# The order of VectorE's work inside an attention batch: maxima four a slot from slot 3, layer norm in two slots, router and head turns one slot later

## The diff under test

The maxima start in slot 3 with four units a slot (before: slot 5, five a slot), so they still end with slot 13; their turn moves from slot 14 to 15, and its second ScalarE step goes behind the last head group's copy. The layer norm's statistics stay in slot 2, and its normalisation moves to slot 3. Turning tokens, queries, keys, splits, the router's steps (but for its statistics and normalisation) and the turns of heads all move one slot later.

```diff
-        SPLIT_SLOTS = (8, 9, 10)
-        NORM_SLOT, XT_SLOT, Q_SLOT, K_SLOT = 2, 6, 7, 8
+        SPLIT_SLOTS = (9, 10, 11)
+        NORM_SLOT, XT_SLOT, Q_SLOT, K_SLOT = 2, 7, 8, 9
+        TURN_SLOTS = (6, 10, 14)
...
-        FIRST_SLOT, PER_SLOT = 5, 5
+        FIRST_SLOT, PER_SLOT = 3, 4
...
-        MAXIMA_SLOT = 14
+        MAXIMA_SLOT = 15
...
                         if h == 0:
                             way.inv_std(act, b - 1)
-                        if h == 2:
+                        if h == 3:
                             way.turned_out(act, b - 1)
                     if nxt and h == MAXIMA_SLOT:
                         first_part(b + 1)
-                    if nxt and h == MAXIMA_SLOT + 1:
-                        second_part(b + 1)
                 group_out(b, NH // 4 - 1)
+                if nxt:
+                    second_part(b + 1)
...
-                    if h % 4 == 1 and h > 1:
-                        group(b, h // 4 - 1)
+                    if h in TURN_SLOTS:
+                        group(b, TURN_SLOTS.index(h))
                     if more and h == NORM_SLOT:
-                        norm(b + 2)
+                        norm_stats(b + 2)
+                    if more and h == NORM_SLOT + 1:
+                        normalize(b + 2)
...
-                        if h == 3:
+                        if h == 4:
                             way.choose(dve, b - 1)
-                        if h == 4:
+                        if h == 5:
                             way.place(dve, b - 1, 1 - par)
...
-                        if h == 1:
+                        if h == 2:
...
                             way.turn(pe, b - 1, 1 - par)
-                        if h == 2:
+                        if h == 3:
                             way.logits(pe, b - 1)
-                        if h == 4:
+                        if h == 5:
                             way.count(pe, b - 1)
-                    if h % 4 == 1 and h > 1:
-                        turn_heads(b, h // 4 - 1, more)
+                    if h in TURN_SLOTS:
+                        turn_heads(b, TURN_SLOTS.index(h), more)
```

## The computation

```python
scores = jnp.einsum('bhqd,bhkd->bhqk', q, k) / scale
scores = jnp.where(causal[None, None], -jnp.inf, scores)
attn = jax.nn.softmax(scores, axis=-1)
out = jnp.einsum('bhqk,bhkd->bhqd', attn, v)
...
x = x + attention(layernorm(x))
logits = layernorm(x) @ router_w
top_vals, top_idx = jax.lax.top_k(logits, K)
```

## The kernel as it stood

| | before |
|---|---|
| time, median of three runs (lowest to highest) | 2659.23 us (2651.91 to 2659.82) |
| profiled execution: time, span | 2651.9 us, 2650.4 us |
| granted TensorE clock over the span | 0.870 |
| TensorE, VectorE, ScalarE busy over the span | 2019.3, 1326.6, 853.5 us |
| one batch, 292 to 384 us: TensorE, VectorE, ScalarE busy | 75.08, 50.17, 35.97 us |
| the same batch: granted TensorE clock | 0.94 |

### Its profile

The page is one execution under the profiler, slowest core; times in us unless marked ns, Lnnn a source line. Parts: engine busy times, 40 slices in busy tenths (PEclk is TensorE's granted clock), DMA queues, the critical chain, the costliest instruction groups (busy, mean ns, idle before and its releaser), DMA issues. The chain is left out here.

```text
span 2650.4 us, 29521 instructions
## 1 busy us (share of the span) xinstructions
PE 2019.3 (76%) x8480; PEld 1100.0 (42%) x8481; DVE 1326.6 (50%) x2188; ACT 853.5 (32%) x1617; POOL 633.6 (24%) x661
## 2 busy tenths in 40 slices
PE   3788868888881999999555777777776379999950
PEld 1344434544541566666321333323332246666630
DVE  4556545455522111111268999999999411111123
ACT  1234433433340222222243444543452122222210
POOL 0001101101111111111276144234432211111136
PEclk9698988988995999999766977987888589999985
DMA  4503430430402511111211000000000161111115
GB/s 146 106 26 64 89 69 21 89 71 20 88 18 90 178 47 44 46 42 47 62 50 46 0 17 16 0 16 16 16 0 16 59 217 44 46 46 44 47 62 150
DMA packets 77055, 150.36 MB, mean 57 GB/s; under 512 B 14465, under 2 KB 48065, under 8 KB 73793
## 3 DMA queue, kind: packets, MB, share of 16 engines
q1 hardware_dynamic: 50848, 77.85, 11.9%
q0 software_dynamic: 26112, 71.34, 8.4%
HBM read 93.17 MB, written 55.57 MB: 56 GB/s over the span
## 5 line engine op out<-in xcount | busy, mean ns | idle before, releaser
L1764 PE MATMUL ma_yp<-ma_hC,cf 128*128 128x512 f32 x512 | 328.4, 776 | 176.7 <-DVE ma_hC L1649 175.9
L1163 DVE TENSOR_TENSOR f_hid<-f_gate,f_up_p 128x512 f32<-128x512 f32 x144 | 99.1, 688 | 517.3 <-PE f_up_p L1208 517.3
L1639 DVE TENSOR_TENSOR_SCAN ma_hs<-ma_dA,ma_dBx 128x1024 f32<-128x1024 f32 x128 | 306.8, 2397 | 28.1 <-ACT ma_dA L1575 28.1
L1203 PE MATMUL f_gate_p<-f_w,f_exT 128*128 x576 | 274.9, 600 | 1.9 <-ACT f_exT L1137 1.3
L1226 PE MATMUL f_out_p<-f_w,f_hT 128*128 x1152 | 272.7, 380 | 1.5 <-ACT f_hT L1145 1.5
L371 ACT ACTIVATE probs<-sc 128x384 f32<-128x384 f32 (+1 forms) x384 | 185.5, 529 | 266.1 <-PE sc L615 263.9
L1208 PE MATMUL f_up_p<-f_w,f_exT 128*128 x576 | 270.7, 592 | 0.0
L440 DVE TENSOR_REDUCE rowmax<-mx 128x1 f32<-128x384 f32 (+3 forms) x352 | 211.7, 639 | 87.6 <-PE mx L584 83.9
L1764 PEld LDWEIGHTS ma_yp<-ma_hC,cf 128*128 128x128 f32 x512 | 109.4, 232 | 328.8 <-DVE ma_hC L1649 233.2
L1226 PEld LDWEIGHTS f_out_p<-f_w,f_hT 128*128 128x128 f32 x1152 | 208.1, 191 | 24.9 <-issue 2.9
L1123 POOL DMA_DIRECT2D expert_rows_out<-f_yo x136 | 74.1, 545 | 551.6 <-DVE f_yo L1158 538.5
(11 more groups left out here) (201 smaller groups left out, 2680.9 us busy)
## 6 DMA issues: line engine op xcount, KB each, us to landing
f_w<-in_w_dram SPq DMA_DIRECT2D x48, 512.0 KB, 4.7
f_xin<-expert_rows_in POOLq DMA_DIRECT2D x144, 128.0 KB, 2.3
expert_rows_out<-f_yo POOLq DMA_DIRECT2D x144, 128.0 KB, 2.0
qk_parts<-parts SPq DMA_DIRECT2D x8, 1536.0 KB, 6.5
QS<-qk_parts SPq DMA_DIRECT2D x16, 384.0 KB, 8.8
KS<-qk_parts SPq DMA_DIRECT2D x16, 384.0 KB, 10.1
QS<-qk_parts SPq DMA_DIRECT2D x16, 256.0 KB, 10.9
KS<-qk_parts SPq DMA_DIRECT2D x16, 256.0 KB, 11.2
```

Of the source, the lines that this page charges most:

```text
L1203: last = nc.tensor.matmul(gate_p[par][:, :], xT[par][:, c, :], w1[:, e, c, :], start=c == 0, stop=c == HC - 1)
L1639: nc.vector.tensor_tensor_scan(hs[n % 2][:, :, :].rearrange(flat), dA[n % AHEAD][:, :, :].rearrange(flat), dBx[n % 2][:, :, :].rearrange(f ...
L1764: last = nc.tensor.matmul(yp[:, c, :], ident, hC[n % 2][:, c, :], start=n == 0, stop=n == NS - 1)
```

## Timing with the edit

Run time went up by 1.9%.

The changed kernel takes 2704.57 us (median of 4 runs, 2703.26 to 2712.47) against 2657.48 us before in the same comparison. It is some 47 us slower. The ratio, estimated over all runs and not from the two medians, is 1.0187, 95% interval 1.0161 to 1.0212. The profiled execution has a span of 2702.9 us and a mean granted clock of 0.866 (before: 2650.4 us, 0.870).

What follows compares the result with a forecast made beforehand. TensorE was taken as the engine to follow in the attention stage, only its waits moving. About 3 us gained a batch, mostly taken back by the reload: six batches 0 to 9 us, plus some 5 us; 2651 us, range 2635 to 2669.

Steps and rivals of the forecast that it cites:

- its waits for the maxima: TensorE's waits for VectorE's row maxima in the attention stage, 7.7 us in one batch; forecast to gain 0.5 us a batch.
- The reload of QS and KS: Each batch's reload starts 3 us later; a new TensorE wait near slot 3 of 1.5 to 3 us takes most gain back.
- The forecast slower end: About 2670 us, if the new QS and KS wait is 5 us a batch and placing stalls TensorE longer; slower 0.19.
- The router turn: TensorE's turn of normalised router tokens, one slot later; its 2.4 us wait should shrink to about 1 us.
- The filled gap at the end of a batch: The turn of the maxima moves behind the last scores, into the 1.7 us wait for exponentials: about 1 us gained.
- The loop's stall: The loop's 14.5 us stall, where the turn comes behind more work; with first and last batch some 5 us gained.
- The first and last batch: The two attention batches without the reload of QS and KS; with the loop's stall some 5 us gained.

## Afterwards

### Why the prediction was wrong

The prediction was 2651 us, some 0.3% faster; measured were 2704.57 us, 1.0187 times before. The main cause is where the change puts VectorE's three splits of queries and keys (2.3, 1.2 and 2.3 us long) in a batch. A batch is a run of 16 slots, one for each head. In most slots TensorE also makes matmuls for the row maxima of the next batch, which VectorE reduces; while VectorE is at another job, TensorE fills its two banks for them and waits. With only the splits moved from slots 9, 10 and 11 to 10, 11 and 12, the changed kernel took 2669.77 us: 34.8 of the 47 us came back. The third split alone, moved from slot 11 to 12, gave back 17.3 us (2687.28 us).

- **The step that failed: that only TensorE's waits could move, and that its waits for the maxima would shrink by 0.5 us a batch, since both long VectorE jobs, the placing of tokens for the experts and the first split, stand between maxima before and after.** For these two jobs the waits did stay about as long: 2.35 and 3.23 us before, 2.24 and 3.15 us after, in the batch that was read closely. What was left out is what TensorE has to do in the slot of each job. Even slots hold a weighing of values of 2.35 us at full clock, odd slots hold none, and a shift by one slot swaps them. Before, the third split ran beside a weighing and nobody waited; after, it sits in an odd slot and TensorE waits 2.05 us in each of five batches. In the batch that was read closely, waits for maxima rose from 7.7 to 10.8 us; over five batches from 35.6 to 53.8 us.
- **The clock was left out of the sum.** The waits behind the placing and the first split now stand right ahead of a weighing, as the new one behind the third split does. In the batch that was read closely the weighings there took 4.04, 3.69 and 4.00 us, not 2.35 us. Over five batches the same matmuls were busy 405.48 us, not 383.06 us, so 22.4 of 40.8 us more are clock; the weighings behind the third split took 8.2 us of that and those behind the placing 7.0 us. The Trainium skill, "TensorE: Matmul & The Clock Gate", Part 1, says the array runs at 1.2 or 2.4 GHz depending on how busy it has been. The trace agrees: behind the 2.05 us wait that ended at 382.08 us the granted clock fell from 1.00 to 0.50, which it held from 384 to 387 us, within that weighing of 4.00 us.
- **The reload of QS and KS, the queries and keys that TensorE reads, was right.** A start 3 us later and a new wait of 1.5 to 3 us a batch were forecast. The last transfer of the first half was issued 0.20 us after the batch's first scores before and 3.26 us after them now, and the wait for it ended 9.7 us after its issue, where 8 to 9 us were taken. The waits were 1.6 to 4.3 us in the five batches that had one. With the store of the parts moved ahead of that of the maxima on the queue, the wait went and 12.5 us came back (2692.08 us). The forecast slower end named this wait, but at 5 us a batch and with placing, not the splits, behind it.
- **The router turn gained less than was forecast.** Its 2.4 us wait went, but 1.5 us of waiting for exponentials came in slot 2, and 1.5 us more for ScalarE's copy of the turned tokens in slot 3, where the router's logits now have no weighing ahead of them. About 1 us was forecast to stay; it was 3.0 us, more than before.
- **The filled gap at the end of a batch was right**: the wait for the last exponentials fell from 1.7 to 0.3 us, as was forecast by about 1 us.
- **The loop's stall shrank as forecast**, from one wait of 14.5 us to 4.9 + 3.4 us. The first and last batch, counted as gains with it, were not: the first took 84.7 us from scores to scores, where it took 81.1 us before, and the last one 45.0 us from its first scores to those of its last head, where it took 42.1 us.
- **How the maxima's start counts.** With the maxima alone put back to five a slot from slot 5, the changed kernel took 2699.82 us: 4.8 us better, not clear of noise. With the splits moved as well, it took 2659.94 us, 1.0019 (1.0008 to 1.0030) of before. The early maxima alone, put into the kernel before, cost 24.5 us (2682.88 us); there the choice of experts falls between them in an odd slot, with a wait of 2.86 us and a weighing of 4.36 us behind it. So the parts interact, and no part has a price of its own.

What stays open: how the other 17.5 us of the splits divide between the first split's odd slot and its wait for the copy of the last keys, made in the same slot. That the slot's parity is not all of it is shown by the kernel before with its splits at 9, 10 and 11: it took only 9 us more (2667.14 us). There the first split stood one slot behind the keys, and TensorE waited 2.67 us for it instead of 3.23 us. No run moved the placing alone, so what its odd slot costs is read from traces only: with the splits at 10, 11 and 12 and the maxima five a slot, the weighings behind it still took 4.04 to 4.15 us, and over five batches TensorE was busy 11.8 us longer than before and idle 11.7 us less.

### What to carry to other kernels

When one engine's work is shifted against another's, list for each long job what the waiting engine has to do in that slot, and not only which jobs stand between which. In a schedule with alternating heavy and light slots, a shift by one slot is a swap of cover. Two buffers between TensorE and VectorE hide one short reduction, not a 2.3 us job. Price a new TensorE wait together with the long matmuls right behind it, since these may run at the lower clock.

### What the runs showed of the hardware

A wait of only 2.05 us was followed by a weighing of 4.00 us where 2.35 us is usual, and with the wait taken away by the third split's move to slot 12 the slot shrank by 3.6 us (8.3 to 4.7 us), more than the wait. Such a wait is not enough by itself: with the splits at 10, 11 and 12 TensorE waited 2.1 to 2.2 us behind the placing in each of five batches, and the weighing behind it took 2.35 us in two of them and 3.6 to 4.0 us in three. What stands behind the wait counts too. In the kernel before, the wait of 3.23 us ended at 341.21 us and the granted clock was 0.50 from 342 to 345 us; this fell on short matmuls, and the next weighing, at 348.50 us, ran at 1.00.

Waits and clock add up: with its splits at 9, 10 and 11 the kernel before waited for maxima 41.5 us over five batches, not 35.6 us, and the same matmuls were busy 388.93 us, not 383.06 us. That is 5.9 us more of each.

VectorE took its instructions in order, even where a later one was ready. In slot 10 of the changed kernel the first bank of maxima was full at 365.50 us (its last matmul ran from 365.28 us for 0.22 us). VectorE stood idle until 366.34 us for the first split, which waited for ScalarE's copy and stands earlier in its program, and read the maxima only behind it, from 368.55 us. The Trainium skill, "TensorE: Matmul & The Clock Gate", Part 1, section "Architectural detail: the array is 16× 32×32, not 1× 128×128", says of the engine queues that those of ScalarE and VectorE are strict FIFO; the trace agrees.
